# State-space stage: order of TensorE's small products, grouped heads, and the decays' subtractions on ScalarE

## The edit

- `attend` issues all products of `xdt` with `CB` first, then all products of the carried state with `EB`; before, they alternated for each pair of heads. Only the first pair starts the bank's accumulation.
- The sums of squares of the three norms, and the two small projections, are issued in turns over their groups of 32 output rows; all their waits come first. Before, one group was issued whole after the other.
- All eight subtractions of a chunk's decays are ScalarE's (`Relu` of the sum less the row, sign turned), and one exponential covers all eight heads; `decay_start` on VectorE goes.
- The first half of the residual on VectorE comes earlier in its slot, and the loads of `EB` are issued earlier.

```diff
@@ sync
                 if (n := chunk(t, 5)) is not None:
                     spread(n)
+                if (n := chunk(t, 6)) is not None:
+                    spread_exp(n)
...
-                if (n := chunk(t, 6)) is not None:
-                    spread_exp(n)
@@ vector
-            def decay_start(n):
-                k, c = divmod(n, NC_)
-                r = n % NCB
-                v.wait_ge(cb_in[r], 16 * (n // NCB + 1))
-                v.wait_ge(S["cums_in"], k + 1)
-                for h in range(NH // 2):
-                    ins = v.tensor_scalar(CB[r][:, h, :], CB[r][:, h, :], cumS[k % 2][:, c, h:h + 1], 0.0, ALU.subtract, ALU.min)
-                ins.then_inc(S["sub_in"], 1)
...
+            def residual_start(k):
+                v.wait_ge(S["xn_in"], k + 1)
+                v.tensor_tensor(xc[:, :, :], xc[:, :, :], RB1[:, 0, :].unsqueeze(1).to_broadcast([P, CH, ST]), ALU.mult).then_inc(S["xr_in"], 1)
+
             def residual(k):
-                v.wait_ge(S["xn_in"], k + 1)
-                own.did(v.tensor_tensor(xc[:, :, :], xc[:, :, :], RB1[:, 0, :].unsqueeze(1).to_broadcast([P, CH, ST]), ALU.mult))
-                own.wait()
+                v.wait_ge(S["xr_in"], k + 1)
                 v.tensor_tensor(XT[k % NXT][:, :, :], XT[k % NXT][:, :, :], xc[:, :, :], ALU.add).then_inc(S["r_in"], 1)
...
-                if t % 2:
-                    for x in range(2):
-                        if (n := chunk(t + x, 7)) is not None:
-                            decay_start(n)
...
+                if (k := at(t, 3)) is not None:
+                    residual_start(k)
                 if (n := chunk(t, 7)) is not None:
                     decay_end(n)
@@ tensor
                 for m in range(NX):
                     for j in range(2):
-                        mm = pe.matmul(k_y[n % 2][j * HD:(j + 1) * HD, m * P:(m + 1) * P], xdt[n % 2][:, 2 * m + j, :], CB[r][:, 2 * m + j, :], start=True, stop=last)
-                    if with_state(n):
+                        mm = pe.matmul(k_y[n % 2][j * HD:(j + 1) * HD, m * P:(m + 1) * P], xdt[n % 2][:, 2 * m + j, :], CB[r][:, 2 * m + j, :], start=(m == 0), stop=(last and m == NX - 1))
+                if with_state(n):
+                    for m in range(NX):
                         for j in range(2):
                             half = slice(j * DS, (j + 1) * DS)
-                            mm = pe.matmul(k_y[n % 2][half, m * P:(m + 1) * P], carried[half, m, :], EB[n % NEB][half, m, :], start=False, stop=True)
+                            mm = pe.matmul(k_y[n % 2][half, m * P:(m + 1) * P], carried[half, m, :], EB[n % NEB][half, m, :], start=False, stop=(m == NX - 1))
                 mm.then_inc(S["y_done"], 1)
...
                     for j, k in row_groups(t):
-                        need, value, tiles, done = (("sq1_in", k + 1, [sq1[:, q, :] for q in range(CH)], "var1_done"), ("sg_in", k + 1, [SG[:, m, :] for m in range(NX)], "rms_done"),
-                                                    ("sq2_in", k + 1, [sq2[:, q, :] for q in range(CH)], "var2_done"))[j]
-                        pe.wait_ge(S[need], value)
-                        means(to[j * NW:(j + 1) * NW, :], tiles).then_inc(S[done], 1)
+                        pe.wait_ge(S[of_group[j][0]], k + 1)
+                    for q in range(NX):
+                        for j, k in row_groups(t):
+                            _, tiles, done = of_group[j]
+                            if q < len(tiles):
+                                mm = pe.matmul(to[j * NW:(j + 1) * NW, :], mean_of[:, 0:NW], tiles[q], start=(q == 0), stop=(q == len(tiles) - 1))
+                                if q == len(tiles) - 1:
+                                    mm.then_inc(S[done], 1)
...
-                            for q in range(CH):
-                                mm = pe.matmul(to[(0 if d == 3 else NW):(NW if d == 3 else 2 * NW), :], w[:, q, :], x[:, q, :], start=(q == 0), stop=(q == CH - 1))
-                            mm.then_inc(S[done], 1)
+                    for _, _, _, need, k, _ in of_half:
+                        pe.wait_ge(S[need], k + 1)
+                    for q in range(CH):
+                        for j, w, x, _, _, done in of_half:
+                            mm = pe.matmul(to[j * NW:(j + 1) * NW, :], w[:, q, :], x[:, q, :], start=(q == 0), stop=(q == CH - 1))
+                            if q == CH - 1:
+                                mm.then_inc(S[done], 1)
@@ scalar
-                for h in range(NH // 2, NH):
+                for h in range(NH):
                     ins = act.activation(CB[r][:, h, :], CB[r][:, h, :], ACT.Relu, bias=cumS[k % 2][:, c, h:h + 1], scale=-1.0)
                 ins.then_inc(S["turned_sub_in"], 1)
 
             def decay(n):
-                low, high = CB[n % NCB][:, 0:NH // 2, :], CB[n % NCB][:, NH // 2:, :]
                 act.wait_ge(S["turned_sub_in"], n + 1)
-                act.activation(high, high, ACT.Exp, scale=-1.0)
-                act.wait_ge(S["sub_in"], n + 1)
-                act.activation(low, low, ACT.Exp).then_inc(S["exp_in"], 1)
+                act.activation(CB[n % NCB][:, :, :], CB[n % NCB][:, :, :], ACT.Exp, scale=-1.0).then_inc(S["exp_in"], 1)
```

More of the change, by code:

```diff
@@ L640, in phase_ssm @@
             "xn_in r_in x_done xcv_in cv_in halo_in silu_in z_done z_in dt_done hg_done dtab_in turned_done dv_in tab_in dabs_in dexp_in du_in "
-            "dln_in dt_in cum_done cums_in ct_in ect_in se_in dts_in cum_out ecum_out sub_in turned_sub_in exp_in dec_in xs_turned gram_done bt_in xdt_in xw_in "
+            "dln_in dt_in cum_done cums_in ct_in ect_in se_in dts_in cum_out ecum_out turned_sub_in xr_in exp_in dec_in xs_turned gram_done bt_in xdt_in xw_in "
             "ce_in y_done snew_done h_in yd_in g_in sg_in out_done tt_in t2_in mean2_done xc2_in sq2_in x3_in x3_out went").split()}
@@ L1168, in _ @@
                     to = bank(("rows", t))
+                    of_group = (("sq1_in", [sq1[:, q, :] for q in range(CH)], "var1_done"), ("sg_in", [SG[:, m, :] for m in range(NX)], "rms_done"),
+                                ("sq2_in", [sq2[:, q, :] for q in range(CH)], "var2_done"))
                     for j, k in row_groups(t):
-                        need, value, tiles, done = (("sq1_in", k + 1, [sq1[:, q, :] for q in range(CH)], "var1_done"), ("sg_in", k + 1, [SG[:, m, :] for m in range(NX)], "rms_done"),
-                                                    ("sq2_in", k + 1, [sq2[:, q, :] for q in range(CH)], "var2_done"))[j]
-                        pe.wait_ge(S[need], value)
-                        means(to[j * NW:(j + 1) * NW, :], tiles).then_inc(S[done], 1)
+                        pe.wait_ge(S[of_group[j][0]], k + 1)
[6 more added lines that the diff above has]
+                                    mm.then_inc(S[done], 1)
                 if t in tab_slots:
@@ L1176, in _ @@
                     to = bank(("tab", b))
-                    for d, w, x, need, value, done in ((3, w_dt, xn[(at(t, 3) or 0) % 2], "xn_in", at(t, 3), "dt_done"), (19, w_tab, x3, "x3_in", at(t, 19), "hg_done")):
-                        if value is not None:
-                            pe.wait_ge(S[need], value + 1)
-                            for q in range(CH):
-                                mm = pe.matmul(to[(0 if d == 3 else NW):(NW if d == 3 else 2 * NW), :], w[:, q, :], x[:, q, :], start=(q == 0), stop=(q == CH - 1))
-                            mm.then_inc(S[done], 1)
+                    of_half = [part for part in ((0, w_dt, xn[(at(t, 3) or 0) % 2], "xn_in", at(t, 3), "dt_done"), (1, w_tab, x3, "x3_in", at(t, 19), "hg_done")) if part[4] is not None]
+                    for _, _, _, need, k, _ in of_half:
[5 more added lines that the diff above has]
+                                mm.then_inc(S[done], 1)
                 for d, tiles in ((3, (0,)), (4, (1, 2)), (5, (3, 4))):
```

## The program it belongs to

```python
dt = jax.nn.softplus(dt + dt_bias)
dA = jnp.exp(dt * -jnp.exp(A_log))

def step(state, inp):
    dA_t, dt_t, B_t, C_t, x_t = inp
    state = state * dA_t[:, :, None, None] + (dt_t[:, :, None] * x_t)[..., None] * B_t[:, None, None, :]
    y = jnp.einsum('bhpn,bn->bhp', state, C_t)
    return (state, y)
...
y = jnp.moveaxis(ys, 0, 1) + Dp[None, None, :, None] * xs
y = _rmsnorm(y * jax.nn.silu(z), gnorm_w, 1e-05)
return x + jnp.einsum('ble,de->bld', y, W_out)
```

## Where the time went without the edit

| | before |
|---|---|
| median of 3 runs | 5552.59 us (5551.75 to 5554.05) |
| profiled execution | 5546.57 us |
| its span | 5544.8 us |
| busy, TensorE | 5079.1 us (92%) |
| busy, VectorE | 3857.8 us (70%) |
| busy, ScalarE | 2123.5 us (38%) |
| busy, GpSimd | 1278.8 us (23%) |

### Its profile

How to read it: one execution, slowest core, us unless ns; L and a number is a source line. 1 busy time by engine, 2 the same in 40 slices (tenths; PEclk the granted TensorE clock), 3 DMA queues, 4 the chain that set the end, 5 groups by cost and what they waited for, 6 DMA issues and landing times. The chain is left out here.

```text
span 5544.8 us, 59652 instructions
## 1 busy us (share of the span) xinstructions
PE 5079.1 (92%) x20391; PEld 2308.6 (42%) x20391; DVE 3857.8 (70%) x7259; ACT 2123.5 (38%) x3395; POOL 1278.8 (23%) x1066
## 2 busy tenths in 40 slices
PE   6999999999314899999999998699999999999999
PEld 2333333333113444444444444255555554444444
DVE  3766676666687899999999997056666664045656
ACT  2333333333000666666666665133333332331111
POOL 0000000000000011111111111488788771700000
PEclk9999999999656999999999999799999999999999
DMA  4243342210000343343344333222122211226765
GB/s 192 94 168 144 130 179 98 112 57 20 13 0 31 87 115 111 109 122 115 108 116 120 113 111 83 82 56 53 52 56 52 56 50 56 59 64 224 225 221 186
DMA packets 345454, 560.29 MB, mean 101 GB/s; under 512 B 95920, under 2 KB 170644, under 8 KB 344504
## 3 DMA queue, kind: packets, MB, share of 16 engines
q1 hardware_dynamic: 232880, 286.30, 17.4%
q0 software_dynamic: 77696, 200.59, 10.8%
q10 hardware_dynamic: 34568, 69.49, 3.5%
HBM read 308.37 MB, written 247.66 MB: 100 GB/s over the span
## 5 line engine op out<-in xcount | busy, mean ns | idle before, releaser
L2220 PE MATMUL tail_k_h<-tail_X,tail_w 128*128 128x512 f32 x2048 | 913.9, 599 | 19.8 <-DMA tail_T<-t2F 12.7
L1889 POOL DMA_INDIRECT tail_G<-table,tail_src_i x512 | 795.9, 1555 | 208.1 <-issue 154.2
L2331 ACT ACTIVATE tail_H<-tail_k_h,tail_b 128x512 f32<-128x512 f32 x512 | 349.4, 687 | 894.1 <-PE tail_k_h L2220 893.9
L2231 PE MATMUL tail_k_o<-tail_H,tail_w 128*128 128x512 f32 x1472 | 646.7, 592 | 0.0
L1950 DVE TENSOR_TENSOR tail_hot<-tail_lanes,tail_digits 128x16384 bf16<-128x16384 bf16 x48 | 417.3, 8694 | 260.1 <-PE tail_k_counts L2208 258.4
L2220 PEld LDWEIGHTS tail_k_h<-tail_X,tail_w 128*128 128x128 f32 x2048 | 385.6, 191 | 495.2 <-issue 467.3
L414 PE MATMUL conv_pH<-conv_Y,conv_ffn 128*128 128x512 f32 x1024 | 498.1, 616 | 5.0 <-DVE conv_Y L330 2.8
L2231 PEld LDWEIGHTS tail_k_o<-tail_H,tail_w 128*128 128x128 f32 x1472 | 279.7, 190 | 352.1 <-issue 352.1
L562 ACT ACTIVATE conv_H<-conv_pH,conv_ffn_b 128x512 f32<-128x512 f32 x256 | 175.9, 687 | 460.4 <-PE conv_pH L414 460.4
L2322 ACT ACTIVATE tail_YS<-tail_k_o,tail_b_c 128x512 f32<-128x512 f32 x184 | 126.5, 688 | 505.2 <-PE tail_k_o L2231 505.2
L414 PEld LDWEIGHTS conv_pH<-conv_Y,conv_ffn 128*128 128x128 f32 x1024 | 179.4, 190 | 299.3 <-issue 215.9
(11 more groups left out here) (401 smaller groups left out, 8467.0 us busy)
## 6 DMA issues: line engine op xcount, KB each, us to landing
running<-conv_nothing POOLq DMA_DIRECT2D x32, 3072.0 KB, 21.4
ssm_CB<-cumT SPq DMA_DIRECT2D x128, 512.0 KB, 5.0
early<-tail_YS ACTq DMA_DIRECT2D x92, 512.0 KB
tail_YE<-early SPq DMA_DIRECT2D x23, 2048.0 KB, 16.9
ssm_EB<-ecumT SPq DMA_DIRECT2D x224, 128.0 KB, 3.9
tail_ge<-gates SPq DMA_DIRECT2D x23, 1024.0 KB, 9.0
conv_X<-x POOLq DMA_DIRECT2D x16, 1024.0 KB
t<-conv_X SPq DMA_DIRECT2D x16, 1024.0 KB, 4.0
```

The costliest lines, as they stand in the source:

```text
L1889: pool.indirect_dma_start(G[u][:, c, :], None, D["table"], bass.IndirectOffsetOnAxis(ap=src_i[u][:, c:c + 1], axis=0), bounds_check=M - 1, ...
L2220: mm = pe.matmul(k_h[m % 3][:, :], w1[:, x, k, f * P:(f + 1) * P], X[j % 2][:, k, :], start=(k == 0), stop=(k == CH - 1))
L2231: mm = pe.matmul(k_o[o][:, :], w2[:, x, f, o * P:(o + 1) * P], H[x % 2][:, f, :], start=(f == 0), stop=(f == FT - 1))
L2331: act.activation(H[x % 2][:, f, :], k_h[m % 3][:, :], ACT.Gelu, bias=b1[:, x, f:f + 1]).then_inc(M_["gelu_in"], 1)
```

## Measured

The kernel now needs 0.67% less time.

The changed kernel takes 5515.35 us (median of 6 runs, 5507.01 to 5523.44) against 5552.17 us before (6 runs, 5550.26 to 5554.05). The ratio is 0.9933, with a 95% interval of 0.992 to 0.9946: 0.67% faster, 37 us of the 94 us forecast.

The account below looks back on a forecast made before the run. TensorE was taken to pace the stage, with VectorE right behind. Grouping's 104 us less 10 us for the rest and for filling and draining gave 5458 us, range 5435 to 5508, with chance 0.93 of faster.

Parts of the forecast that it names:

- The grouping saves 0.93 us in each of 112 chunks, 104 us: Products into `k_y` of chunks with a state: grouped by shape, 2.0 us instead of 2.94, all on TensorE's path.
- ScalarE's longer run mostly falls into its idle time, 10 us for the rest and for filling and draining: ScalarE's decays: 2.4 us more a pair of chunks, mostly hidden; 10 us taken off for the rest and the pipeline's ends.
- The way to end slower: Grouping saves nothing and longer decays delay the copy for the turned projections in 32 tiles: 78 us more, 5630 us; chance 0.04.
- VectorE stops being a second limit: VectorE, busy 291.60 of 300 us right behind TensorE, is relieved of four subtractions a chunk and no longer limits.
- The sums of squares and the small projections issued in turns bring nothing: On TensorE: about no gain, since two row groups already start 10 ns apart when issued one behind the other.

## Looking back

### Why the prediction was wrong

The direction was right, the size was not: 94 us were forecast, 37 us came. The main cause is a wait that the change itself makes. ScalarE copies the small projections to a tile `dtab`, and TensorE turns that copy; the copy stands behind ScalarE's run of decays, which is longer now, and TensorE comes for it sooner. TensorE waits 43.8 us for it in all, against 2.1 us before, and in 12 of 14 images of the steady part its clock fell to the lower level for 3.4 us behind the longer of the two waits. With the copy alone moved ahead of the exponentials, the changed kernel took 5462.44 us, 93 us less than the kernel before beside it (5555.38 us) instead of 37: the 56 us between them are nearly all of the 57 us that were missing.

- **The grouping saves 0.93 us in each of 112 chunks, 104 us: right.** The products into `k_y` of a chunk with a state fell from 2.94 to 2.045 us, and with the copy moved the products took 3.13 us less a tile, 100 us over 32 tiles. The reason was read rightly from one chunk without a state, whose 16 records of one shape took 0.93 us: it is the change of shape that costs. Six changes fewer saved 0.90 us, 0.15 us each. The change also starts the bank's accumulation once and not for each pair of heads, but that is not it: the chunk without a state took 0.92 us with either. The Trainium skill (TensorEngine Tiling (Array Packing), Key Properties) says that changing the tiling mode, not just the tile, drains TensorE; the traces agree that such a change costs time, 0.15 us between 128x64 and 64x64; that it is a drain no run here shows.
- **ScalarE's longer run mostly falls into its idle time, 10 us for the rest and for filling and draining: the step that failed.** It was argued from a mean: 8.6 us of a 12.5 us chunk busy before, at most 9.8 of 11.7 after. That sum held (233.71 of 300 us, 9.6 us of a 12.4 us chunk), but the wait depends on one place. In every fourth slot the copy stands behind 16 subtractions and two exponentials in ScalarE's program, and TensorE comes for it 1.8 us after the small projections end. ScalarE's 2.4 us more had to be set against the room there: before, ScalarE waited about 1 us ahead of the copy in one tile of an image and 0.04 us in the other, and the copy lay ready 1.0 us before TensorE came. Without the grouping the relieved VectorE let ScalarE begin its run about 1 us earlier (its waits for VectorE there fell from 32.0 to 11.7 us between 2300 and 3300 us), and the copy was just in time, in one of the two tiles 0.2 us late. The gain forecast for TensorE was left out at this place: with the grouping the small projections end 1.8 us closer to the start of ScalarE's run. TensorE turns the copy 1.95 us late in one tile of an image (1.78 us of it idle) and 0.9 us in the other. The 10 us for the rest was a fair size for what is left without that wait: with the copy moved ahead, the products other than those into `k_y` took 0.33 us more a tile, 10.6 us in all.
- **The way to end slower named the right place with the wrong condition.** The copy that the turned projections wait for was named, but only for the case that the grouping saves nothing. The runs show the opposite: with the old order of the products and everything else changed, TensorE waited only 4.6 us for it and the kernel took 5553.14 us, 0.9997 of before. Only the faster TensorE runs far into ScalarE's copy.
- **The clock was left out.** The sum goes by the granted clock of 1.00 of the stretch before and has no term for a fall. After a wait of 1.78 us the 32 records of `k_y` took 3.61 us instead of 2.04 us: 1.57 us more. With the wait gone the drops went too, while the products stayed grouped, so their density was not the cause.
- **VectorE stops being a second limit: right, and it was needed.** With the grouping as the only change the kernel took 5537.99 us, 0.9964 of before; VectorE was busy 293.00 of 300 us and TensorE waited 67.8 us for its carried state. Neither part is worth much alone (17 us for the grouping, and 2 us, not clear of zero, for all else without it); together they are worth 37 us, and 93 us with the copy out of the way.
- **The sums of squares and the small projections issued in turns bring nothing: right.** The 8 records of the small projections took 1.85 us before and 1.84 us after, the 16 of the sums of squares 3.59 and 3.56 us. This is read from the two traces; that part was not run by itself, nor were the earlier residual and the earlier loads of `EB`.

### What to carry to other kernels

When a busy engine is made faster, look again at every hand-over from the engines that follow it: set the slack at each such place (how long the giver waited there, and how long its result lay ready) against both the gain of the taker and the work added ahead of the giver. An engine at 78% can still be late every time if one small copy stands behind a long run in its program; moving that copy up was worth about 1.0% here, more than the 0.67% of the change itself. Two engines that are both nearly full have to be relieved together, or the gain of one turns into waiting for the other.

### What the hardware showed that was not expected

- In the kernel before, four records of `w_dt` are issued ahead of four of `w_tab`, yet in time they alternate: the first `w_tab` record starts 10 ns behind the first `w_dt` record (2843.01 and 2843.00) and not behind the fourth. TensorE let products of another group of output rows overtake, so writing them in turns had nothing left to give. The Trainium skill (TensorE: Matmul & The Clock Gate, Part 3) says of its traces that matmuls start and end strictly in program order; these records say otherwise for two groups of output rows, and the measurement decides.
- Waits of TensorE of 1.78 to 1.90 us for ScalarE's copy, in a stage that is otherwise full, were followed by 3.4 us at the lower clock in 12 of 14 images, and by none in two (1.80 and 1.79 us). Waits of 0.71 to 0.78 us at the same place, in the next tile, were followed by none. The length of the wait alone does not decide it: with the grouping as the only change, 28 waits of 1.3 to 2.8 us for the carried state between 1900 and 3300 us went with 8 drops, and the longest without one was 2.41 us. What else decides stays open.
